# Attention stage of a two-layer block: the order of mask matmuls, splits, joins and maxima on three engines

## The chip, the cores and the metric

One core of one Trainium2 chip runs the whole program. The metric is the device time of one execution in microseconds (us). TensorE (PE, with its weight loads as PEld), VectorE (DVE), ScalarE (ACT), GpSimd (POOL) and the DMA queue (SP) run side by side, each works through its own list of instructions in order, and they wait for each other through semaphores.

## The reference

The program computes two pre-norm layers on 16 sequences of 256 tokens with 128 features: causal attention with 16 heads, a mixture of 8 experts, a delta-rule attention and a feed-forward part with blockwise FP4 weights and inputs. The change lies in the first of these four:

```python
xh = x.reshape(b, t, h, c)                       # 16 heads of 8 features
scale = d ** (-0.25)
q = einsum('bthc,oc->btho', xh, Wq) * scale
k = einsum('bthc,oc->btho', xh, Wk) * scale
v = einsum('bthc,oc->btho', xh, Wv)
scores = einsum('bihc,bjhc->bhij', q, k)
scores = where(j > i, -inf, scores)
attn = softmax(scores, axis=-1)
y = einsum('bhij,bjhc->bihc', attn, v).reshape(b, t, d)
return y @ Wu.T + bu
```

## The kernel before

The attention stage goes through the 16 sequences (`b`), and in each through four groups of four heads (`g`). One such group is called a phase here, numbered `n = 4 b + g`, so there are 64 of them. Each head `r` of a group has a bank of PSUM, banks 2 to 5. For each head the kernel computes the scores twice: once as S, of which DVE takes the maximum of every row (`maxima`, line 684, one TENSOR_REDUCE for a head), and once transposed, as S^T with the maximum folded into the operands, of which ACT takes the exponential (`exponents`, line 606). The two uses share the head's bank, so the bank goes through mask, S, maxima, mask, S^T, exponentials, and around again. The masks are matmuls of a constant: `mask_max` (line 411) ahead of S, `mask_t` (line 416) ahead of S^T.

In phase n PE issues two bursts (`burst`). The first (`s = 0`) has S^T of phase n for the heads 2 and 3 (banks 4 and 5) and S of phase n+2 for the heads 0 and 1 (banks 2 and 3). The second (`s = 1`) has them the other way round. In a burst, L432 and L435 are S^T, L421 is S. Each mask_max waits until the exponentials of its bank are taken (`p_ready`), each mask_t until the maximum of its bank is taken (`max_done`). In the first burst of phase n that is the maximum of phase n+1 for heads 2 and 3, in the second the maximum of phase n+2 for heads 0 and 1. Between the bursts PE multiplies the probabilities of the phase before with v (`outputs`, lines 455 and 459) and transposes the maxima (`turn_max`, line 442). Behind the second burst it projects q and k of the group four phases ahead (`project_qk`, line 407), and then it does one of the steps that finish the sequence before (`turn_outputs`, `turn_y`, `unify`: lines 469, 475, 483).

The projection goes through bank 1. ACT reads the bank (`split`, lines 599 and 600) and DVE combines it with what ACT wrote (`join`, lines 676 and 678, operands `att_qs` and `att_ks`). Only then is `qk_ready` raised, for which the next projection waits.

In a phase DVE does, in this order: `tops` (line 691), the join of phase n+3, the maxima of heads 0 and 1, `with_max` (line 696, which puts the maxima into the operand of S^T), the tail, the maxima of heads 2 and 3. The tail depends on g: with g = 0 the residual add and its statistics (lines 715 and 122) from sequence 2 on, with g = 1 and 2 a reciprocal and a product (`divide`, lines 702 and 703), with g = 3 a copy of y (line 709); these three from sequence 1 on. ACT does the exponentials of heads 2 and 3, those of heads 0 and 1, and then the split of phase n+4; in the phases with g = 0 and 2 it also stores outputs and v. The order is written out by hand in the functions called `phase`.

Of the kernel before, what the change touches and what calls it, by code (L numbers as in the profile page):

```python
# [16 lines left out]
B, T, D = 16, 256, 128  # L17
# [4 lines left out]
G = 4  # L22
R = H // G
# [72 lines left out]
def build(nc, t):  # L96
    ctx = ExitStack()
    with ctx:
# [179 lines left out]
        with s:  # L278
# [112 lines left out]
            with nc.Block() as block:  # L391
                @block.tensor
                def _(pe):
# [20 lines left out]
                    def mask_t(r):  # L414
                        out = bank[A_BANK + r][:, :].rearrange("p (w j) -> p w j", w=2)[:, :, 0:P]
                        pe.matmul(out, identb[:, :], maskT[:, :, :], start=True, stop=False, skip_group_check=True)
# [69 lines left out]
                    def burst(n, par, g, s, ahead, last):  # L486


                        max_of, t_of = PAIRS[s], PAIRS[1 - s]
                        nextpar, nextg = (par, g + 2) if g + 2 < G else (1 - par, g - 2)  # L490
                        if ahead:
                            for r in max_of:
                                if s == 1:
                                    pe.wait_ge(p_ready, n * R + (TURN[r] + 1))
                                elif known(n, 0):
                                    pe.wait_ge(max_done, R + r + 1)
                                else:
                                    pe.wait_ge(p_ready, n * R + (TURN[r] + 1 - R))
                                mask_max(r)
                            if s == 0:  # L500
                                pe.wait_ge(qk_ready, n + 3)
                        for r in t_of:
                            if s == 0 and not last:
                                pe.wait_ge(max_done, n * R + (R + r + 1))
                            elif ahead:
                                pe.wait_ge(max_done, n * R + (2 * R + r + 1))
                            else:
                                pe.wait_ge(p_ready, n * R + (TURN[r] - R + 1))
                            mask_t(r)
                        if s == 0:  # L510
                            pe.wait_ge(qm_ready, n + 1)
                        for step in range(2):
                            for r in t_of:
                                scores_t(par, g, r, step)
                            if ahead:
                                for r in max_of:
                                    scores(nextpar, nextg, r, step)

                    def phase(b, par, _=None):
                        first, final = known(b, 0), known(b, B - 1)  # L520
                        for g in range(G):
                            n = b * G + g
                            ahead = not (final and g + 2 >= G)
                            burst(n, par, g, 0, ahead, final and g == G - 1)
                            if g:
                                outputs(b, par, g - 1)
                            elif not first:
                                outputs(b - 1, 1 - par, G - 1)
                            if not (final and g == G - 1):
                                if g == 1 and not final:  # L530
                                    pe.wait_ge(vt_ready, b + 2)
                                elif g == 3 and not final:
                                    pe.wait_ge(va_ready, b + 2)
                                turn_max(n + 1, (g + 1) % G)
                            burst(n, par, g, 1, ahead, final and g == G - 1)
                            if not final:
                                pe.wait_ge(qk_ready, n + 4)
                                project_qk(b + 1, g)
                                if g == 0:
                                    pe.wait_ge(qm_ready, n + 2)  # L540
                                    project_v(b + 1)
                                elif g == 2:
                                    pe.wait_ge(qm_ready, n + 2)
                                    turn_v(b + 1)
                            if not first:
                                if g < 2:
                                    turn_outputs(b - 1, g)
                                elif g == 2:
                                    turn_y(b - 1)
                                else:  # L550
                                    unify(b - 1)

                    pe.wait_ge(zero, 3)
                    project_v(0)
# [20 lines left out]
                    project_qk(0, 3)  # L575
                    sequences(pe, phase)
                    outputs(B - 1, 1, G - 1)
                    turn_outputs(B - 1, 0)
                    turn_outputs(B - 1, 1)
                    turn_y(B - 1)  # L580
# [3 lines left out]
                def _(act):  # L584
                    def store_v(b):
                        act.wait_ge(v_full, b + 1)
                        act.activation(vT[:, :], bank[0][:, 0:T], ACT.Identity).then_inc(vt_ready, 1)
# [28 lines left out]
                    def phase(b, par, _=None):  # L616
                        first, final = known(b, 0), known(b, B - 1)
                        for g in range(G):
                            n = b * G + g
                            after(act, p_used, n - 1)  # L620
                            exponents(n, g, PAIRS[1])
                            if g == 0 and not first:
                                store_outputs(b - 1, 1)
                            elif g == 2:
                                store_outputs(b, 0)
                            exponents(n, g, PAIRS[0])
                            if not final:
                                split(n + 4, g)
                                if g == 0:
                                    store_v(b + 1)  # L630
                                elif g == 2:
                                    store_va(b + 1, 1 - par)

                    store_v(0)
# [1 line left out]
                    split(1, 1)  # L636
                    store_va(0, 0)
                    split(2, 2)
                    split(3, 3)
                    sequences(act, phase)  # L640
                    store_outputs(B - 1, 1)

# [26 lines left out]
                def _(dve):  # L669
# [50 lines left out]
                    def phase(b, par, loop=None):  # L720
                        first, final = known(b, 0), known(b, B - 1)
                        for g in range(G):
# [2 lines left out]
                            ahead = not (final and g >= 2)  # L725
                            if more:
                                tops(n + 1, (g + 1) % G)
                            if not final or g == 0:
                                join(n + 3, par if g == 0 else 1 - par, (g + 3) % G)
                            if ahead:  # L730
                                for r in PAIRS[0]:
                                    maxima(n + 2, (g + 2) % G, r)
                            if more:
                                with_max(n + 1, par if g < G - 1 else 1 - par, (g + 1) % G)
                            if g == 0:
# [1313 lines left out]
```

## Time and profile before

| what | value |
|---|---|
| time, median of 3 runs | 1319.76 us (1318.41 to 1322.3) |
| the profiled execution | 1322.3 us, of which the span of the trace is 1320.5 us |
| PE, weight loads (PEld), DVE, ACT, POOL: busy share of the span | 86%, 65%, 81%, 62%, 8% |
| attention stage, from the first S^T to the last maximum | about 49 to 340 us of the span |

The span is the time from the first to the last instruction in the trace. A busy share is an average over stages; matmuls are pipelined and their ends are modelled, so a PE that is busy all the time may still stand for short times. In the rows, "idle before <-X" is how long the engine had nothing to do before the row and whose result ended that.

### The profile page before, as it was taken

To read this page: it belongs to the slowest core of one execution; us is meant where nothing else is said; L and a number is where in the kernel's file an instruction comes from. 1 tells how busy PE (TensorE), PEld (TensorE's weight loads), DVE (VectorE), ACT (ScalarE), POOL (GpSimd) and SP (SyncE) were. 2 spreads that over 40 slices of the span, in tenths; PEclk is the share of its full clock that TensorE was granted. 3 is DMA by queue.
4 is the path that set the end of the run, shared out by engine and by line. 5 is a ranking of instruction groups with operands and counts; after the bars stand their busy time and mean duration, and the time that the engine had idled before them with its cause. 6 is when DMAs were issued, how large, how long until landed. Compare 5 with 4: busy or idle time off the path is not lost. (4 is left out here: it accounts for less than half of the span.)

```text
span 1320.5 us, 20358 instructions
## 1 busy us (share of the span) xinstructions
PE 1135.7 (86%) x6939; PEld 864.1 (65%) x6939; DVE 1071.1 (81%) x3043; ACT 817.2 (62%) x1525; POOL 101.5 (8%) x261
## 2 busy tenths in 40 slices
PE   2899999999787799999999977969988888556686
PEld 2466666666576577888888864538877777444565
DVE  7678888888647669787787774879999999969996
ACT  3466666666557698999999976735444444226341
POOL 0111111111012100000000000000000000001331
PEclk9999999999869999999999996979999999878896
DMA  6000000000000023111112100000000000000001
GB/s 208 1 2 1 1 2 2 2 2 1 1 0 1 1 75 109 54 48 49 45 48 62 49 24 0 1 0 1 1 1 1 1 1 1 1 18 0 17 17 32
DMA packets 22488, 29.11 MB, mean 22 GB/s; under 512 B 1729, under 2 KB 11697, under 8 KB 22385
## 3 DMA queue, kind: packets, MB, share of 16 engines
q1 hardware_dynamic: 22384, 27.82, 6.9%
q8 instruction: 55, 0.90, 0.3%
q14 instruction: 49, 0.39, 0.1%
HBM read 25.01 MB, written 2.80 MB: 21 GB/s over the span
## 5 line engine op out<-in xcount | busy, mean ns | idle before, releaser
L1125 DVE TENSOR_TENSOR ffn_hl<-ffn_hid,ffn_hh 128x512 fp32r<-128x512 f32 x256 | 172.9, 689 | 82.2 <-ACT ffn_hh L1066 80.0
L1058 ACT ACTIVATE ffn_hid<-bank,ffn_b1T 128x512 f32<-128x512 f32 x256 | 175.9, 687 | 30.9 <-PE bank L964 23.6
L1648 ACT ACTIVATE delta_kwq<-bank 128x512 f32<-128x512 f32 x192 | 107.1, 605 | 121.9 <-DVE delta_corr L1678 82.5
L606 ACT ACTIVATE att_prob<-bank 128x384 f32<-128x384 f32 x256 | 111.6, 488 | 92.0 <-PE bank L435 91.9
L1066 ACT ACTIVATE ffn_hh<-ffn_hid 128x512 fp32r<-128x512 f32 x256 | 161.9, 632 | 8.2
L684 DVE TENSOR_REDUCE att_mx<-bank 128x3 f32<-128x384 f32 x256 | 130.1, 551 | 8.0 <-PE bank L421 7.0
L1595 PE MATMUL bank<-delta_kq,delta_sel 128*128 128x256 f32 x512 | 116.2, 381 | 0.0
L962 PE MATMUL bank<-ffn_xh,ffn_w1h 128*128 128x512 f32 x256 | 105.7, 413 | 0.0
L1595 PEld LDWEIGHTS bank<-delta_kq,delta_sel 128*128 128x128 f32 x512 | 96.2, 190 | 12.5
L980 PE MATMUL bank<-ffn_hh,ffn_w2h 128*128 128x512 f32 x256 | 100.5, 392 | 2.9 <-DVE ffnw_w1n L1159 2.5
L963 PE MATMUL bank<-ffn_xh,ffn_w1l 128*128 128x512 f32 x256 | 101.9, 398 | 0.0
L964 PE MATMUL bank<-ffn_xl,ffn_w1h 128*128 128x512 f32 x256 | 101.4, 396 | 0.0
L981 PE MATMUL bank<-ffn_hh,ffn_w2l 128*128 128x512 f32 x256 | 101.1, 395 | 0.0
L982 PE MATMUL bank<-ffn_hl,ffn_w2h 128*128 128x512 f32 x256 | 100.8, 394 | 0.0
L1605 PE MATMUL bank<-delta_mkq,const 128*128 128x256 f32 x256 | 64.5, 409 | 38.0 <-DVE delta_corr L1678 38.0
L1957 POOL TENSOR_TENSOR fp_hid<-fp_silu,fp_up 128x352 f32<-128x352 f32 x32 | 34.3, 1089 | 809.4 <-ACT fp_up L1886 757.2
L1704 DVE TENSOR_TENSOR delta_mkq<-delta_state,delta_kwq 128x512 f32<-128x512 f32 x128 | 82.3, 684 | 9.9 <-ACT delta_kwq L1648 9.9
L1605 PEld LDWEIGHTS bank<-delta_mkq,const 128*128 128x128 f32 x256 | 51.0, 204 | 51.0 <-DVE delta_corr L1678 43.7
L407 PE MATMUL bank<-xnT,att_wqk 128*128 128x256 f32 x256 | 74.0, 412 | 1.9 <-DVE att_ks L678 1.9
L676 DVE SCALAR_TENSOR_TENSOR att_qs<-bank,const,att_tmp 128x256 fp32r<-128x256 f32 x64 | 31.0, 484 | 49.2 <-ACT att_tmp L600 49.2
L1595 PE MATMUL bank<-delta_wu,delta_sel 128*128 128x256 f32 x256 | 60.2, 390 | 8.7 <-PEq L1373 8.7
L421 PE MATMUL bank<-att_ks,att_qs 24*128 24x256 f32 x512 | 63.5, 331 | 0.0
(240 smaller groups left out, 2476.3 us busy)
## 6 DMA issues: line engine op xcount, KB each, us to landing
ffnw_w1n<-gates SPq DMA_DIRECT2D x64, 256.0 KB, 3.2
x<-in_L_attn_x SPq DMA_DIRECT2D x4, 512.0 KB, 6.4
ffnw_w2n<-in_L_ffn_w SPq DMA_DIRECT2D x1, 2048.0 KB
out_x<-x SPq DMA_DIRECT2D x8, 256.0 KB, 2.2
fp4w<-ffnw_w2n SPq DMA_DIRECT2D x1, 560.0 KB, 3.1
const<-in_const SPq DMA_DIRECT2D x1, 400.0 KB
fp_wgn<-fp4w SPq DMA_DIRECT2D x1, 384.0 KB, 3.1
ffnw_w2n<-in_L_ffn_w_down SPq DMA_DIRECT2D x1, 176.0 KB, 4.2
```

The source lines that it names most:

```text
L606: act.activation(prob[:, g % 2, r, :], bank[A_BANK + r][:, 0:3 * P], ACT.Exp).then_inc(p_ready, 1)
L684: dve.tensor_reduce(mx[:, :, g * R + r], bank[A_BANK + r][:, 0:3 * P].rearrange("p (k j) -> p k j", k=3), AX.X, ALU.max).then_inc(max_done, 1)
L962: pe.matmul(out, w1h[:, n, :], xhs, start=True, stop=False)
L963: pe.matmul(out, w1l[:, n, :], xhs, start=False, stop=False)
L964: pe.matmul(out, w1h[:, n, :], xls, start=False, stop=True).then_inc(h_full, 1)
L981: pe.matmul(out, w2l[:, n, :], hh[:, n % 4, :], start=False, stop=False)
L1058: act.activation(hid[:, n % 4, :], bank[n % 4][:, :], ACT.Gelu_apprx_tanh, bias=b1T[:, n:n + 1]).then_inc(hid_ready, 1)
L1066: act.activation(hh[:, n % 4, :], hid[:, n % 4, :], ACT.Identity).then_inc(hh_ready, 1)
L1125: dve.tensor_tensor(hl[:, n % 4, :], hid[:, n % 4, :], hh[:, n % 4, :].bitcast(F32), ALU.subtract).then_inc(hl_ready, 1)
L1595: last = pe.matmul(bank[RING[m % EARLY]][:, j * NBT:(j + 1) * NBT], sel[:, 2 * (m % 4) + j, :], rows, start=True, stop=True)
L1605: pe.matmul(bank[4][:, 0:NBT], ident, rows[:, e], start=(e == 0), stop=False, skip_group_check=True)
L1648: act.activation(to[:, e:e + 2], bank[RING[m % EARLY]][:, :].rearrange("p (e m b) -> p e m b", e=2, b=B), ACT.Identity).then_inc(spread_in, 1)
```

## The change

Five pieces of order change, all in the attention stage.

In a burst, mask_t now stands ahead of mask_max, and the wait for `qk_ready` behind both. On PE the step that finishes the sequence before stands ahead of the second burst instead of behind the projection, and unify has moved on by one phase. On ACT the split of phase n+3 stands between the two pairs of exponentials of phase n; before, the split of phase n+4 stood at the end. On ACT too, the store of outputs and that of v are rearranged. On DVE the maxima of heads 0 and 1 stand ahead of the join.

```diff
 # burst (PE)
                         max_of, t_of = PAIRS[s], PAIRS[1 - s]
+                        for r in t_of:
+                            if s == 0 and not last:
+                                pe.wait_ge(max_done, n * R + (R + r + 1))
+                            elif ahead:
+                                pe.wait_ge(max_done, n * R + (2 * R + r + 1))
+                            else:
+                                pe.wait_ge(p_ready, n * R + (TURN[r] - R + 1))
+                            mask_t(r)
                         if ahead:
                             for r in max_of:
...
                                 mask_max(r)
                             if s == 0:
                                 pe.wait_ge(qk_ready, n + 3)
-                        for r in t_of:
...
-                            mask_t(r)
 # phase (PE)
                                 turn_max(n + 1, (g + 1) % G)
+                            if g == 0:
+                                if b_after(b, 2):
+                                    unify(b - 2)
+                            elif not first:
+                                if g < 3:
+                                    turn_outputs(b - 1, g - 1)
+                                else:
+                                    turn_y(b - 1)
                             burst(n, par, g, 1, ahead, final and g == G - 1)
...
-                            if not first:
-                                if g < 2:
-                                    turn_outputs(b - 1, g)
-                                elif g == 2:
-                                    turn_y(b - 1)
-                                else:
-                                    unify(b - 1)
 # after the last phase (PE)
                     outputs(B - 1, 1, G - 1)
+                    unify(B - 2)
 # phase (ACT)
                             exponents(n, g, PAIRS[1])
+                            if not final or g == 0:
+                                split(n + 3, (g + 3) % G)
+                            exponents(n, g, PAIRS[0])
                             if g == 0 and not first:
                                 store_outputs(b - 1, 1)
+                            if g == 0 and not final:
+                                store_v(b + 1)
                             elif g == 2:
                                 store_outputs(b, 0)
-                            exponents(n, g, PAIRS[0])
-                            if not final:
-                                split(n + 4, g)
-                                if g == 0:
-                                    store_v(b + 1)
-                                elif g == 2:
+                                if not final:
                                     store_va(b + 1, 1 - par)
 # ahead of the first phase (ACT)
                     split(2, 2)
-                    split(3, 3)
 # phase (DVE)
                                 tops(n + 1, (g + 1) % G)
-                            if not final or g == 0:
-                                join(n + 3, par if g == 0 else 1 - par, (g + 3) % G)
                             if ahead:
                                 for r in PAIRS[0]:
                                     maxima(n + 2, (g + 2) % G, r)
+                            if not final or g == 0:
+                                join(n + 3, par if g == 0 else 1 - par, (g + 3) % G)
```

The three places that the prediction speaks of, in a phase with g = 3 in the middle of the stage. ACT first, before the change; `att_prob` is the exponentials of the head in that bank, `att_tmp` the split:

```order
L606 ACTIVATE att_prob<-bank4 128x384 [waits att_st_full,att_p_used]
L606 ACTIVATE att_prob<-bank5 128x384 [waits att_st_full]
L606 ACTIVATE att_prob<-bank2 128x384 [waits att_st_full]
L606 ACTIVATE att_prob<-bank3 128x384 [waits att_st_full]
L599 ACTIVATE att_tmp<-bank1,const 128x256 [waits att_qk_ready,att_qk_full]
L600 ACTIVATE att_tmp<-bank1,const 128x256
```

The same stretch of ACT after it (the lines of the file have moved on by two):

```order
L608 ACTIVATE att_prob<-bank4 128x384 [waits att_st_full,att_p_used]
L608 ACTIVATE att_prob<-bank5 128x384 [waits att_st_full]
L601 ACTIVATE att_tmp<-bank1,const 128x256 [waits att_qk_ready,att_qk_full]
L602 ACTIVATE att_tmp<-bank1,const 128x256
L608 ACTIVATE att_prob<-bank2 128x384 [waits att_st_full]
L608 ACTIVATE att_prob<-bank3 128x384 [waits att_st_full]
```

The split now stands behind the exponentials of banks 4 and 5 and ahead of those of banks 2 and 3. DVE in the same phase, before the change, from tops to the second pair of maxima; `att_mx` from a bank is a maximum, `att_qs` and `att_ks` the join, `att_qm` with_max, `att_ynT` the tail:

```order
L691 TENSOR_TENSOR att_mx<-att_mx 128x4 [waits att_max_done]
L676 SCALAR_TENSOR_TENSOR att_qs<-bank1,const,att_tmp 128x256 [waits att_st_full,att_part]
L678 SCALAR_TENSOR_TENSOR att_ks<-bank1,const,att_tmp 128x256
L684 TENSOR_REDUCE att_mx<-bank2 128x3 [waits att_s_full]
L684 TENSOR_REDUCE att_mx<-bank3 128x3 [waits att_s_full]
L696 TENSOR_TENSOR att_qm<-bank0,att_qs 128x256 [waits att_st_full,att_mt_full]
L709 COPY att_ynT<-bank7 128x256 [waits att_yt_full]
L684 TENSOR_REDUCE att_mx<-bank4 128x3 [waits att_s_full]
L684 TENSOR_REDUCE att_mx<-bank5 128x3 [waits att_s_full]
```

The same stretch of DVE after it:

```order
L692 TENSOR_TENSOR att_mx<-att_mx 128x4 [waits att_max_done]
L685 TENSOR_REDUCE att_mx<-bank2 128x3 [waits att_s_full]
L685 TENSOR_REDUCE att_mx<-bank3 128x3 [waits att_s_full]
L677 SCALAR_TENSOR_TENSOR att_qs<-bank1,const,att_tmp 128x256 [waits att_st_full,att_part]
L679 SCALAR_TENSOR_TENSOR att_ks<-bank1,const,att_tmp 128x256
L697 TENSOR_TENSOR att_qm<-bank0,att_qs 128x256 [waits att_st_full,att_mt_full]
L710 COPY att_ynT<-bank7 128x256 [waits att_yt_full]
L685 TENSOR_REDUCE att_mx<-bank4 128x3 [waits att_s_full]
L685 TENSOR_REDUCE att_mx<-bank5 128x3 [waits att_s_full]
```

The join (`att_qs`, `att_ks`, waiting for `att_part`, the split) has moved behind the maxima of banks 2 and 3 and stays ahead of those of banks 4 and 5. PE at the head of a first burst, before the change; `att_maskS` is mask_max, `att_maskT` mask_t:

```order
L411 MATMUL bank2<-att_maskS,att_identb 128x256 [waits att_p_ready]
L411 MATMUL bank3<-att_maskS,att_identb 128x256 [waits att_p_ready]
L416 MATMUL bank4<-att_maskT,att_identb 128x2x128 [waits att_max_done,att_qk_ready]
L416 MATMUL bank5<-att_maskT,att_identb 128x2x128 [waits att_max_done]
L432 MATMUL bank4<-att_qm,att_ks 128x256 [waits att_qm_ready]
```

The same place of PE after it:

```order
L416 MATMUL bank4<-att_maskT,att_identb 128x2x128 [waits att_max_done]
L416 MATMUL bank5<-att_maskT,att_identb 128x2x128 [waits att_max_done]
L411 MATMUL bank2<-att_maskS,att_identb 128x256 [waits att_p_ready]
L411 MATMUL bank3<-att_maskS,att_identb 128x256 [waits att_p_ready]
L432 MATMUL bank4<-att_qm,att_ks 128x256 [waits att_qm_ready,att_qk_ready]
```

The pair that waits for the maxima of banks 4 and 5 is now the first of the burst, and the wait for the join (`qk_ready`) stands at L432.

## Rows read from the trace of the kernel before

**Rows 1.** The page: busy time of each engine, its share of the span, and instructions.
```profile
PE 1135.7 (86%) x6939; PEld 864.1 (65%) x6939; DVE 1071.1 (81%) x3043; ACT 817.2 (62%) x1525; POOL 101.5 (8%) x261
```

**Rows 2.** Stages: length; busy PE, PEld, DVE, ACT, POOL (instructions); clock; DMA, GB/s.
```profile
45.00:50.00 5.00, 4.16 (x33) 2.38 (x31) 4.82 (x13) 2.32 (x6) 1.43 (x5) 1.00 0.00 0
150.00:200.00 50.00, 49.30 (x534) 33.46 (x537) 40.57 (x106) 32.45 (x75) 8.03 (x36) 1.00 0.01 2
345.00:350.00 5.00, 2.61 (x28) 1.45 (x28) 2.01 (x7) 1.17 (x3) 0.00 (x0) 1.00 0.00 0
350.00:355.00 5.00, 1.45 (x9) 0.96 (x8) 3.31 (x27) 1.93 (x4) 0.00 (x0) 0.67 0.00 0
```

**Rows 3.** Waits from 60 to 340 us: total, times, longest one.
```profile
PEld bank L416 <- DVE att_mx L684: 18.3, 51, 0.4
...
DVE att_qs L676 <- ACT att_tmp L600: 40.5, 58, 0.7
...
ACT att_prob L606 <- PE bank L435: 86.8, 117, 1.6
```

**Rows 4.** Timeline of one phase (g = 0) and its neighbours: start, length, engine, instruction.
```profile
199.31 0.38 PE L411 MATMUL bank<-att_maskS,att_identb 128*128 128x256 bf16 x2
...
199.84 0.38 PE L432 MATMUL bank<-att_qm,att_ks 26*128 26x256 f32 x2
...
200.03 0.48 DVE L676 SCALAR_TENSOR_TENSOR att_qs<-bank,const,att_tmp 128x256 fp32r<-128x256 f32 x1 [0.74 <-ACT att_tmp L600]
...
200.43 0.47 DVE L678 SCALAR_TENSOR_TENSOR att_ks<-bank,const,att_tmp 128x256 fp32r<-128x256 f32 x1
200.44 0.87 ACT L606 ACTIVATE att_prob<-bank 128x384 f32<-128x384 f32 x2 [0.44 <-PE bank L435]
...
200.82 1.01 DVE L684 TENSOR_REDUCE att_mx<-bank 128x3 f32<-128x384 f32 x2
...
201.19 0.60 ACT L613 ACTIVATE att_usb<-bank 128x512 f32<-128x512 f32 x1
...
201.75 0.41 DVE L696 TENSOR_TENSOR att_qm<-bank,att_qs 128x256 fp32r<-128x256 f32 x1
201.89 0.10 PEld L416 LDWEIGHTS bank<-att_maskT,att_identb 128*128 128x128 bf16 x1 [0.36 <-DVE att_mx L684]
202.08 0.41 DVE L715 TENSOR_TENSOR x<-bank,x 128x256 f32<-128x256 f32 x1
...
202.10 0.39 PE L432 MATMUL bank<-att_qm,att_ks 26*128 26x256 f32 x2
...
202.54 1.13 PE L407 MATMUL bank<-xnT,att_wqk 128*128 128x256 f32 x4
...
202.93 1.00 DVE L684 TENSOR_REDUCE att_mx<-bank 128x3 f32<-128x384 f32 x2
...
203.71 0.47 ACT L599 ACTIVATE att_tmp<-bank,const 128x256 fp32r<-128x256 f32 x1 [0.20 <-PE bank L407]
...
204.67 0.48 DVE L676 SCALAR_TENSOR_TENSOR att_qs<-bank,const,att_tmp 128x256 fp32r<-128x256 f32 x1 [0.54 <-ACT att_tmp L600]
...
204.91 0.38 PE L432 MATMUL bank<-att_qm,att_ks 26*128 26x256 f32 x2
...
209.30 0.38 PE L432 MATMUL bank<-att_qm,att_ks 26*128 26x256 f32 x2
```

**Rows 5.** Timeline: the tails of phases with g = 3 and g = 2.
```profile
197.43 0.41 DVE L709 COPY att_ynT<-bank 128x256 f32<-128x256 f32 x1
...
211.55 0.25 DVE L702 RECIPROCAL att_rden<-bank 128x16 f32<-128x16 f32 x1
...
212.18 1.02 DVE L684 TENSOR_REDUCE att_mx<-bank 128x3 f32<-128x384 f32 x2
```

**Rows 6.** Timeline: the first burst of phase 1 and that of phase 61.
```profile
54.61 0.38 PE L432 MATMUL bank<-att_qm,att_ks 26*128 26x256 f32 x2
...
335.50 0.39 PE L432 MATMUL bank<-att_qm,att_ks 26*128 26x256 f32 x2
```

More of the change, by code:

```diff
@@ L501, in burst @@
                                 pe.wait_ge(qk_ready, n + 3)
-                        for r in t_of:
[L503 to L506, printed above, removed]
-                            else:
-                                pe.wait_ge(p_ready, n * R + (TURN[r] - R + 1))
-                            mask_t(r)
                         if s == 0:
@@ L544, in phase @@
                                     turn_v(b + 1)
-                            if not first:
-                                if g < 2:
-                                    turn_outputs(b - 1, g)
-                                elif g == 2:
-                                    turn_y(b - 1)
-                                else:
-                                    unify(b - 1)
                     pe.wait_ge(zero, 3)
```

## The prediction

> **What bounds the kernel now.** The page comes first: PE is the busiest engine, 1135.7 of 1320.5 us [rows 1]. The change touches only the attention stage, so the stages view comes second: in a steady stretch of that stage PE is busy for 49.30 of 50 us at the full clock (1.00, that is 2.4 GHz), DVE for 40.57, ACT for 32.45 [rows 2]. Read alone, that says PE has nothing left to give. The waits come third. In 280 us of this stage the only real stall of PE is the second mask_t matmul of a burst (L416), held by a maximum (L684) 51 times, 18.3 us in all; DVE waits 40.5 us for the split of ACT (L599, L600) ahead of its join (L676), 58 times; ACT waits for scores [rows 3]. Fourth, the timeline of one phase shows how these belong together [rows 4]. The second burst stands at L416 until 201.89, because the pair of maxima that started at 200.82 is late; it is late because DVE stood before the join at 200.03 for ACT's split, and the split waits for the projection L407 that PE issues behind its second burst. So the kernel runs in a loop: second burst, projection, split, join, first pair of maxima, second burst of the next phase.
>
> How long is a phase? The first L432 of phase 1 starts at 54.61, that of phase 61 at 335.50: 280.89 us for 60 phases, 4.68 each [rows 6]. A phase in which PE never stalled took 209.30 - 204.91 = 4.39 [rows 4].
>
> **The change, part by part.** No matmul, activation or vector operation is added or dropped; all is order, and the price lies in who waits for whom.
>
> *DVE: first pair of maxima ahead of the join.* This cuts the old loop: the maxima of banks 2 and 3 can start when the first burst's scores are there, which is before 200.82, when DVE came free in the old order. The 18.3 us of stalls at L416 go. That is the gain.
>
> *PE: mask_t ahead of mask_max, transposes of the outputs ahead of the second burst.* The two mask_max matmuls no longer cover the time until the maxima arrive. In the second burst nothing is lost, since maxima come earlier there and the moved transposes lie in front. In the first burst mask_t waits for the other pair of maxima (banks 4 and 5), those at the end of DVE's phase; before, they began at 202.93 and were long done.
>
> *ACT: the split of phase n+3 between the two pairs of exponentials of phase n, instead of that of n+4 at the end of the phase.* Here is the price. Before, the split was issued a phase earlier and DVE waited for it 0.7 us at most [rows 3]. Now it stands behind the exponentials of banks 4 and 5, and these wait for the first burst of the same phase. DVE takes its instructions in order, so behind the waiting join stand with_max, the tail of the phase (residual add, division or the copy of y) and the second pair of maxima. For that pair waits mask_t of the next first burst. This closes a new loop inside one phase, each piece of which the trace shows:
>
> - first L432 to the first exponential: 200.44 - 199.84 = 0.60
> - two exponentials, start to the next start on ACT: 201.19 - 200.44 = 0.75
> - split, start to the join's start: 204.67 - 203.71 = 0.96
> - join, start to the next start on DVE: 200.82 - 200.03 = 0.79
> - with_max, start to next start: 202.08 - 201.75 = 0.33
> - the tail: add with its statistics 202.93 - 202.08 = 0.85 [rows 4]; division 212.18 - 211.55 = 0.63; copy of y at most its own 0.41 [rows 5]. By group of heads 0, 1, 2, 3: 0.85, 0.63, 0.63, 0.41, together 2.52
> - pair of maxima, start to end: 1.02 (L684 at 212.18) [rows 5]
> - its end to the weight load of the second mask_t: 200.82 + 1.01 = 201.83 to 201.89, so 0.06
> - from there over two mask_max to L432. Bounds: 0.21 with no mask between (201.89 to 202.10) plus two masks at 0.11 makes 0.43; in the first burst of before the second mask begins a weight load at about 0.53 ahead of L432 (199.31 to 199.84, where the row gives the first mask's matmul, which starts with the second one's load). I take the middle, 0.48, as neither row has this wait and these masks at once.
>
> Without a tail the loop is 0.60 + 0.75 + 0.96 + 0.79 + 0.33 + 1.02 + 0.06 + 0.48 = 4.99, say 5.0; with tails 5.85, 5.63, 5.63 and 5.41, so 22.52 for a sequence of four phases. [rows 4, 5] That is above PE's own 4.39 and above the 4.68 of now: PE will stand at mask_t in each first burst. The moved work on PE and the earlier first maxima lie inside this wait and give nothing.
>
> One more wait appears, in front of the projection L407: it needs the join, which ends 0.60 + 0.75 + 0.96 + 0.40 + 0.48 = 3.19 after L432 (the join's second half starts 0.40 after the first and takes 0.47). PE gets there about 2.7 after L432 (202.54 - 199.84), so it stands some 0.5 us. From L407 to the next L432 PE takes at most 204.91 - 202.54 = 2.37, and that includes the transposes that now lie elsewhere; 3.19 + 2.37 = 5.56 is below the 5.85 of that same phase. So it is hidden in the loop above. [rows 4]
>
> *The sum.* Phases 1 to 60 all have a join. Sequence 0 has no tail: 3 x 5.0 = 15.0. Sequence 1 has no add: 22.52 - 0.85 = 21.67. Sequences 2 to 14: 13 x 22.52 = 292.76. The first phase of sequence 15: 5.85. Together 335.3 against 280.9: +54.4. Phase 0 pays the same difference once, about +0.6. The last three phases have no join, keep their time, and the last projection of y (unify), now behind the last phase, costs less than 1 us. I take +55. The profiled execution took 1322.3 (its span of 1320.5 and 1.8 around it), which makes 1377; it was 2.5 above the median of the three runs, so the forecast is 1375.
>
> *A rule on the other side.* The row shows one repeated gap on the busiest engine, 18.3 us [rows 3]. The Trainium skill (Perfetto Trace Analysis, Optimization Strategy) says to look for the gaps of the most contended engine, find what it waits for, and make that start or finish sooner; this change does just that for the gap that the trace shows, and by the rule alone the sum would be -18 instead of +55. The loop is why I don't go by it: the rule's gap closes and another opens.
>
> **The rivals.**
>
> *Faster: the new loop doesn't bind and PE runs without stalls.* Place: mask_t of the first burst. It decides if the second pair of maxima still arrives before PE comes to it, that is if the loop is at most 4.4 instead of 5.0 to 5.85. For it: PE at 49.30 of 50 looks like the bound [rows 2], and the stall of L416 is real. Against it: the loop's pieces are read from single instructions on engines that work in order, and the code gives no way round. Time: 1322.3 - 18.3 = 1304, less 2.5: 1301.5.
>
> *Far slower: the clock falls.* PE would be busy 4.4 of 5.6 us, 78%, with two pauses a phase. The trace has PE at 4.16 of 5 us with the clock at 1.00, and even at 2.61 of 5; it fell to 0.67 in the next stretch, with 1.45 of 5, after which it stood at the lower level [rows 2]. So 78% speaks against a fall, though pauses of this rhythm aren't in the trace. At the lower level (1.2 GHz) PE's own 4.39 becomes at most 8.8, which then binds; a quarter of the phases at that level would add 15 x (8.8 - 5.6) = 48: some 1423. The Trainium skill (TensorE: Matmul & The Clock Gate, HAM oscillation) tells of kernels whose clock drops anew in each pause between groups of matmuls; no row here shows that in attention.
>
> *Slower by less: part of the loop overlaps.* If a piece that I count whole runs beside another (say the tail of 0.63, because the pair of maxima doesn't have to stand behind it in time), a phase takes 5.0 and the sum is 60 x 0.32 = +19: 1339. Against it: DVE's order has the tail before the pair.
>
> **How the numbers follow.** The forecast has 84 in 100, faster 6, clock 6, overlap 4. The forecast's own spread: mask term 0.43 to 0.53 is 60 x 0.05 = 3 us either way; nine hand-overs, each perhaps 0.03 off, together up to 0.27 a phase, 16 us either way; so 1358 to 1395, which leaves out the three rivals and the edges. About 0.3% (4 us) is what a measurement of this kernel can tell from no change. Faster 0.06 is the first rival; the same 0.03 is taken from the faster and overlap cases ending near zero; slower 0.91 is the rest.
>
> **What would show it.** In the profile after: the time from L432 to L432 of a first burst near 5.6 on average, longest in the phase with the add; mask_t of the first burst (L416) waiting for L684 about 1 us nearly every phase, some 50 us or more in all; the idle time before the join (L676) on DVE still there and behind the split that follows the exponentials; no stall left in the second burst; the clock at 1.00. The prediction is wrong if PE's busy share in this stage stays at 98%, if first-burst L416 doesn't wait, or if the stage is longer because of a lower clock.

## The result and the profile after

The changed kernel takes 1373.12 us (median of 4 runs, 1372.36 to 1374.12; eight executions in all lie between 1365.09 and 1374.28) against 1321.03 us for the kernel before: a ratio of 1.0384, 95% interval 1.0351 to 1.0419. It is 52 us slower; 55 had been forecast. The profiled execution took 1372.5 us with a span of 1370.7.

The page first, the same line as in [rows 1]: TensorE is busy 15 us longer in a span that is 50 us longer.

```profile
PE 1150.5 (84%) x6939; PEld 859.7 (63%) x6939; DVE 1069.5 (78%) x3043; ACT 813.8 (59%) x1525; POOL 101.4 (7%) x261
```

The stages view of the steady stretch, columns as in [rows 2]. TensorE was busy there for 49.30 of 50 us and is now for 44.60, still at the full clock:

```profile
150.00:200.00 50.00, 44.60 (x467) 27.52 (x469) 34.33 (x89) 26.55 (x62) 7.47 (x33) 1.00 0.00 1
```

The waits from 60 to 390 us, columns as in [rows 3] (total, times, longest; L685 was L684, L677 and L679 were L676 and L678, L602 was L600):

```profile
PEld bank L416 <- DVE att_mx L685: 47.1, 118, 2.1
PEld bank L407 <- DVE att_ks L679: 32.9, 58, 0.8
...
DVE att_qs L677 <- ACT att_tmp L602: 40.8, 59, 0.7
```

The wait of mask_t (L416) for the maxima went from 18.3 us in 51 pieces to 47.1 in 118, two for each phase, one for each of its two matmuls in the first burst; the longest, 2.1, stands at the stage's end. The wait of the projection L407 for the join is new, 32.9 us. DVE stands before the join as long as it did.

One phase of the timeline, with g = 1 and so with a division as its tail, from a first burst to the next:

```profile
205.21 0.39 PE L432 MATMUL bank<-att_qm,att_ks 26*128 26x256 f32 x2
...
205.81 0.87 ACT L608 ACTIVATE att_prob<-bank 128x384 f32<-128x384 f32 x2 [1.15 <-PE bank L435]
205.81 1.02 DVE L685 TENSOR_REDUCE att_mx<-bank 128x3 f32<-128x384 f32 x2 [0.90 <-PE bank L421]
...
206.56 0.48 ACT L601 ACTIVATE att_tmp<-bank,const 128x256 fp32r<-128x256 f32 x1
...
207.13 0.38 PE L416 MATMUL bank<-att_maskT,att_identb 128*128 128x256 bf16 x2
...
207.53 0.48 DVE L677 SCALAR_TENSOR_TENSOR att_qs<-bank,const,att_tmp 128x256 fp32r<-128x256 f32 x1 [0.69 <-ACT att_tmp L602]
...
208.32 0.41 DVE L697 TENSOR_TENSOR att_qm<-bank,att_qs 128x256 fp32r<-128x256 f32 x1
208.46 0.73 PEld L407 LDWEIGHTS bank<-xnT,att_wqk 128*128 128x128 f32 x4 [0.50 <-DVE att_ks L679]
...
208.65 0.25 DVE L703 RECIPROCAL att_rden<-bank 128x16 f32<-128x16 f32 x1
...
209.14 1.01 DVE L685 TENSOR_REDUCE att_mx<-bank 128x3 f32<-128x384 f32 x2
209.75 0.10 PEld L416 LDWEIGHTS bank<-att_maskT,att_identb 128*128 128x128 bf16 x1 [0.56 <-DVE att_mx L685]
...
210.21 0.10 PEld L416 LDWEIGHTS bank<-att_maskT,att_identb 128*128 128x128 bf16 x1 [0.37 <-DVE att_mx L685]
...
210.65 0.39 PE L432 MATMUL bank<-att_qm,att_ks 26*128 26x256 f32 x2
```

Read it as a chain, each row's start against the next: S^T at 205.21, exponentials 205.81, split 206.56, join 207.53, with_max 208.32, division 208.65, second maxima 209.14, their end 210.15, mask_t 210.21, S^T of the next phase 210.65. Together 5.44: at each step the row starts as soon as its engine is free or as the row before it in the chain has ended. The first maxima start at 205.81, at once, and the second burst's mask_t at 207.13 waits for nothing: the old stall is gone.

### The profile page after: what moved, and what is told of

Same layout as the page of the kernel before. It is cut to its first block and busy times, and to the rows that moved or that the text cites. A ratio compares the mean times of both kernels' runs of the same rounds, so it can differ in the third digit from the quotient of the medians.

```text
span 1370.7 us, 20358 instructions
## 1 busy us (share of the span) xinstructions
PE 1150.5 (84%) x6939; PEld 859.7 (63%) x6939; DVE 1069.5 (78%) x3043; ACT 813.8 (59%) x1525; POOL 101.4 (7%) x261
## 5 line engine op out<-in xcount | busy, mean ns | idle before, releaser
L685 DVE TENSOR_REDUCE att_mx<-bank 128x3 f32<-128x384 f32 x256 | 130.1, 551 | 56.7 <-PE bank L421 56.7
L1596 PEld LDWEIGHTS bank<-delta_kq,delta_sel 128*128 128x128 f32 x512 | 96.2, 190 | 12.5
L407 PE MATMUL bank<-xnT,att_wqk 128*128 128x256 f32 x256 | 73.5, 410 | 24.1 <-DVE att_ks L679 24.1
L416 PE MATMUL bank<-att_maskT,att_identb 128*128 128x256 bf16 x256 | 60.7, 279 | 17.1 <-DVE att_mx L685 15.8
L407 PEld LDWEIGHTS bank<-xnT,att_wqk 128*128 128x128 f32 x256 | 44.1, 192 | 40.7 <-DVE att_ks L679 37.0
L677 DVE SCALAR_TENSOR_TENSOR att_qs<-bank,const,att_tmp 128x256 fp32r<-128x256 f32 x64 | 31.0, 484 | 48.3 <-ACT att_tmp L602 48.3
```

The lines of the kernel that those rows point to most:

```text
L407: last = pe.matmul(bank[1][:, k * T:(k + 1) * T], wqk[:, k, g, :], xs, start=True, stop=True)
L685: dve.tensor_reduce(mx[:, :, g * R + r], bank[A_BANK + r][:, 0:3 * P].rearrange("p (k j) -> p k j", k=3), AX.X, ALU.max).then_inc(max_done, 1)
L1596: last = pe.matmul(bank[RING[m % EARLY]][:, j * NBT:(j + 1) * NBT], sel[:, 2 * (m % 4) + j, :], rows, start=True, stop=True)
```

## The experiments

Theory 1: the split behind the exponentials, with the join ahead of the second maxima, closes a loop inside one phase, and this loop is the whole loss. The rival: TensorE's new order (mask_t ahead of its cover, transposes ahead of the second burst) costs it.

**One engine's order undone, ScalarE.** The edit, on the changed kernel:

```diff
                             exponents(n, g, PAIRS[1])
-                            if not final or g == 0:
-                                split(n + 3, (g + 3) % G)
...
                             exponents(n, g, PAIRS[0])
...
+                            if not final:
+                                split(n + 4, g)
...
                     split(2, 2)
+                    split(3, 3)
```

(and its stores of outputs and of v where they had been)

> The changed kernel with ScalarE's order of before (split of phase n+4 behind both pairs of exponentials, stores as before); TensorE and VectorE keep the new order. Theory 1 (the split behind the exponentials closes the loop): the join is ready when VectorE comes to it, the loop shrinks to L432, first maxima, join, with_max, tail, second maxima, mask_t: 0.60+0.93+0.79+0.33+1.02+0.06+0.44 = 4.17 and tails of 0.85, 0.49, 0.49, 0.33, so 18.84 for a sequence against 18.76 of the kernel before: 1322 to 1326 us. Rival (TensorE's new order, mask_t ahead of its cover and transposes ahead of the second burst, costs the time): stays near 1373 us.

Measured: 1320.89 us, ratio to before 0.999 (0.9976 to 1.0004), 1 us below the expected range. First bursts in its timeline, three phases of 4.65, 4.49 and 5.00 where 4.66, 4.50 and 5.02 were expected:

```profile
208.15 0.38 PE L432 MATMUL bank<-att_qm,att_ks 26*128 26x256 f32 x2
...
212.80 0.39 PE L432 MATMUL bank<-att_qm,att_ks 26*128 26x256 f32 x2
...
217.29 0.38 PE L432 MATMUL bank<-att_qm,att_ks 26*128 26x256 f32 x2
...
222.29 0.38 PE L432 MATMUL bank<-att_qm,att_ks 26*128 26x256 f32 x2
```

The rival falls as the cause of the 52 us: with TensorE's new order in place and the split back, the loss is gone. But nothing is won either. The loop that is left (first maxima, join, tail, second maxima) is as long as the one it replaced: phases 1 to 60 take 280.28 us in this trace and 280.89 in that of before. What TensorE's order costs by itself is a run further down. The stores of ScalarE moved in the same edit as the split. They aren't the cause: in the changed kernel the phases with g = 1 and 3 have no store and take 5.44 and 5.27, which is the loop.

**ScalarE's order alone**, the kernel before with this edit and the stores moved:

```diff
                             exponents(n, g, PAIRS[1])
+                            if not final or g == 0:
+                                split(n + 3, (g + 3) % G)
...
                             exponents(n, g, PAIRS[0])
...
-                            if not final:
-                                split(n + 4, g)
...
                     split(2, 2)
-                    split(3, 3)
```

> The kernel before with ScalarE's new order alone. Theory 1: the join, still first on VectorE, now waits for the split behind the exponentials, and both pairs of maxima stand behind it. Loop 0.60+0.75+0.96+0.79+0.93+0.33+1.02+0.06+0.21 = 5.65 and tails, with the second burst's scores as a floor of 6.28: about 25.3 for a sequence against 18.76: 1410 to 1422 us, slower than the changed kernel. Rival (TensorE's order costs the time, the split is harmless): 1321 us.

Measured: 1490.29 us, ratio 1.1287 (1.125 to 1.1323). The direction is theory 1's; the size was missed, by 68 us from the upper end of the range. First the timeline of two phases, of an execution that took 1500.05 us:

```profile
205.26 0.38 PE L432 MATMUL bank<-att_qm,att_ks 26*128 26x256 f32 x2
...
207.58 0.48 DVE L675 SCALAR_TENSOR_TENSOR att_qs<-bank,const,att_tmp 128x256 fp32r<-128x256 f32 x1 [2.88 <-ACT att_tmp L600]
...
208.37 1.01 DVE L683 TENSOR_REDUCE att_mx<-bank 128x3 f32<-128x384 f32 x2
208.97 0.10 PEld L416 LDWEIGHTS bank<-att_maskT,att_identb 128*128 128x128 bf16 x1 [2.10 <-DVE att_mx L683]
...
209.66 0.39 PE L432 MATMUL bank<-att_qm,att_ks 26*128 26x256 f32 x2
...
212.63 0.38 PE L432 MATMUL bank<-att_qm,att_ks 26*128 26x256 f32 x2
...
217.03 0.39 PE L432 MATMUL bank<-att_qm,att_ks 26*128 26x256 f32 x2
...
219.40 0.38 PE L432 MATMUL bank<-att_qm,att_ks 26*128 26x256 f32 x2
```

Then the stages view of two stretches of it (the clock is the number behind the five engines):

```profile
60.00:100.00 40.00, 31.35 (x210) 18.96 (x211) 17.07 (x42) 13.13 (x31) 3.41 (x16) 0.69 0.00 1
100.00:150.00 50.00, 36.10 (x351) 22.80 (x349) 26.16 (x69) 20.53 (x49) 4.63 (x20) 0.94 0.00 1
```

The join starts 2.32 behind L432, the second burst at 209.66, 4.40 behind it. From there to the next first burst it takes 2.97 and 2.37 (209.66 to 212.63, 217.03 to 219.40): TensorE's own work of that half, projection and transposes. I had put only 1.89 there, that of the second maxima. Phases of 7.37 and 6.77 come out. A sequence at the full clock has one of the first and three of the second, 27.68 us against the 18.7 of before, which is 134 us in 15 sequences. The rest goes with the clock: phases 1 to 60 took 452.8 us in this execution and not 15 x 27.68 = 415, and the phases that are longer, 7.7 to 9.8 us, stand in the stretches where the granted clock has a mean below 1 (0.69 and 0.94 in the two shown), so part of the matmuls runs at 1.2 GHz. In front of the second burst the weight load of mask_t waits 2.1 us in one piece.

**VectorE's order alone**, the kernel before with this edit:

```diff
                                 tops(n + 1, (g + 1) % G)
-                            if not final or g == 0:
-                                join(n + 3, par if g == 0 else 1 - par, (g + 3) % G)
                             if ahead:
                                 for r in PAIRS[0]:
                                     maxima(n + 2, (g + 2) % G, r)
+                            if not final or g == 0:
+                                join(n + 3, par if g == 0 else 1 - par, (g + 3) % G)
```

> The kernel before with VectorE's new order alone (first maxima ahead of the join). Theory 1: the stall of 18 us at mask_t of the second burst goes; what is left is the loop L432, first maxima, join, with_max, tail, second maxima, mask_t: 0.60+0.93+0.79+0.33+1.02+0.06+0.21 = 3.94 and tails, 17.9 for a sequence against 18.76, near TensorE's own 17.6: 1306 to 1311 us. Rival (the join comes later, so the projection that waits for it stalls and takes the gain back): 1321 us.

Measured: 1309.48 us, ratio 0.9917 (0.9892 to 0.9943): 13 us faster than before by the medians, 8 to 14 by the interval, and within the expected range. Its stages view and the waits of the weight loads in the steady part:

```profile
60.00:330.00 270.00, 269.06 (x3018) 185.00 (x3014) 222.16 (x591) 182.14 (x417) 43.15 (x195) 1.00 0.01 2
```

```profile
PEld bank L407 <- DVE att_ks L678: 4.0, 26, 0.2
...
PEld bank L416 <- DVE att_mx L684: 0.3, 1, 0.3
```

TensorE is busy for 269.06 of 270 us. The stall at mask_t fell to 0.3 us (17.1 in the same stretch of before); the join comes later and the projection waits for it, but for 4.0 us in all. (The profiled execution of this run took 1319.1 us, above its median, with the clock at 0.65 and 0.67 from 50 to 60 us; the stretch shown is at 1.00.)

**TensorE's order alone**, the kernel before with mask_t ahead of mask_max and the finishing steps ahead of the second burst:

```diff
+                        for r in t_of:
...
+                            mask_t(r)
                         if ahead:
...
                                 mask_max(r)
...
-                            mask_t(r)
...
+                                if g < 3:
+                                    turn_outputs(b - 1, g - 1)
+                                else:
+                                    turn_y(b - 1)
                             burst(n, par, g, 1, ahead, final and g == G - 1)
```

> The kernel before with TensorE's new order alone. Theory 1: the old loop (second burst, projection, split, join, first maxima) stays, and mask_t loses its cover of two mask matmuls, 0.22 us, in each phase: 0.44+0.44+1.17+0.96+0.79+1.02+0.06 = 4.88 in each of 60 phases against 4.68: 1330 to 1336 us. Rival (this order carries the slowdown): near 1373 us.

Measured: 1334.44 us, ratio 1.0091 (1.0059 to 1.0122). Second bursts in its timeline, 4.86 apart where 4.88 was expected:

```profile
206.53 0.39 PE L432 MATMUL bank<-att_qm,att_ks 26*128 26x256 f32 x2
...
211.39 0.39 PE L432 MATMUL bank<-att_qm,att_ks 26*128 26x256 f32 x2
...
216.26 0.39 PE L432 MATMUL bank<-att_qm,att_ks 26*128 26x256 f32 x2
```

The order costs 12 us on its own, 8 to 16 by the interval. The size is that of the cover that mask_max gave. Its two edits ran together here; the other one, the finishing steps ahead of the second burst, costs nothing in the last run below (1310.3 us, against 1309.5 of VectorE's order alone).

**The tail taken off the loop**, the changed kernel with `add`, `divide` and `store_y` moved behind the second maxima on VectorE:

```diff
                                 with_max(n + 1, par if g < G - 1 else 1 - par, (g + 1) % G)
+                            if ahead:
+                                for r in PAIRS[1]:
+                                    maxima(n + 2, (g + 2) % G, r)
                             if g == 0:
...
                                     store_y(b - 1)
-                            if ahead:
-                                for r in PAIRS[1]:
-                                    maxima(n + 2, (g + 2) % G, r)
```

> The changed kernel with VectorE's tail (add, division, copy of y) moved behind the second pair of maxima. Theory 1: the tail lies on the loop, so it goes from it and a phase takes 4.95, or 5.1 where the projection of v or its transposes follow the projection: about 20.0 for a sequence against 21.8 measured in the changed kernel: 1343 to 1349 us. Rival (the second pair of maxima waits for something else, so that the tail runs beside it): 1373 us.

Measured: 1340.96 us, ratio 1.0161 (1.0142 to 1.0181). Its first bursts, phases of 5.18 (with the projection of v), 4.94 and 4.97:

```profile
208.45 0.38 PE L432 MATMUL bank<-att_qm,att_ks 26*128 26x256 f32 x2
...
213.63 0.38 PE L432 MATMUL bank<-att_qm,att_ks 26*128 26x256 f32 x2
...
218.57 0.38 PE L432 MATMUL bank<-att_qm,att_ks 26*128 26x256 f32 x2
...
223.54 0.38 PE L432 MATMUL bank<-att_qm,att_ks 26*128 26x256 f32 x2
```

The tail did lie on the loop. A sequence takes 20.03 us instead of 21.93, so 1.90 of the 2.16 that its four tails take together are gone; most of the rest stays in the phase with the projection of v (5.18 against 4.95). Over phases 1 to 60 that makes 26.8 us in the two traces (327.05 to 300.29). The medians lie 32 us apart; the profiled execution of this run took 1344.76, 4 above its median. The median is 2 us below what was expected, and where these come from isn't shown.

**TensorE's order undone**, the changed kernel with TensorE's two edits taken back; in a burst:

```diff
-                            mask_t(r)
                         if ahead:
                             for r in max_of:
...
                                 mask_max(r)
...
+                            mask_t(r)
```

> The changed kernel with TensorE's order of before; ScalarE and VectorE keep the new order. Theory 1: the loop stays, with mask_t closer to L432 by two mask matmuls (0.21 instead of 0.44), a phase of 5.2 instead of 5.45: 1357 to 1363 us. Rival (the three orders only work together, so the split without TensorE's order costs as much as in the run with the split alone): above 1400 us.

Measured: 1360.62 us, ratio 1.0301 (1.0283 to 1.0318). A phase with division takes 5.21:

```profile
207.76 0.38 PE L432 MATMUL bank<-att_qm,att_ks 26*128 26x256 f32 x2
...
212.97 0.39 PE L432 MATMUL bank<-att_qm,att_ks 26*128 26x256 f32 x2
```

**VectorE's order undone**, the changed kernel with the join ahead of both pairs of maxima:

```diff
+                            if not final or g == 0:
+                                join(n + 3, par if g == 0 else 1 - par, (g + 3) % G)
                             if ahead:
                                 for r in PAIRS[0]:
                                     maxima(n + 2, (g + 2) % G, r)
-                            if not final or g == 0:
-                                join(n + 3, par if g == 0 else 1 - par, (g + 3) % G)
```

> The changed kernel with VectorE's order of before (join ahead of both pairs of maxima). Theory 1, with what the run of the split alone showed: the second burst stands behind split, join and first maxima, and TensorE's second half or the second maxima follow on it: 0.60+0.75+0.96+0.79+1.02+0.06+0.44 = 4.62 to the second burst and 2.12 to the next first one, 6.7 to 6.9 a phase: 1446 us at the full clock, up to 1490 us if the clock falls as it did there. Rival (with TensorE's new order the split is harmless): near 1335 us.

Measured: 1492.06 us, ratio 1.1285 (1.1266 to 1.1305), 2 us above the range; the mean granted clock was 0.74 from 60 to 100 us. With it all eight combinations of the three orders have been run (medians; the kernel before stood at 1321 to 1322 in each group of runs):

| order of TensorE | ScalarE before, VectorE before | ScalarE before, VectorE new | ScalarE new, VectorE before | ScalarE new, VectorE new |
|---|---|---|---|---|
| before | 1321 | 1309.5 | 1490.3 | 1360.6 |
| new | 1334.4 | 1320.9 | 1492.1 | 1373.1 |

ScalarE's order costs 51 to 52 us with VectorE's new order (1309.5 to 1360.6, 1320.9 to 1373.1), and 158 to 169 without it. TensorE's costs 11 to 13 in three of the four pairs and 2 in the fourth. VectorE's is the only one that wins on its own.

**Toward a better version.** VectorE's edit with two more: the tail behind the second maxima, and TensorE's finishing steps one phase later at their old place (behind the projection):

```diff
-                            if not first:
-                                if g < 2:
-                                    turn_outputs(b - 1, g)
-                                elif g == 2:
+                            if g == 0:
+                                if b_after(b, 2):
+                                    unify(b - 2)
+                            elif not first:
+                                if g < 3:
+                                    turn_outputs(b - 1, g - 1)
+                                else:
                                     turn_y(b - 1)
-                                else:
-                                    unify(b - 1)
```

> The kernel before with three edits: first maxima ahead of the join, the tail behind the second maxima, and TensorE's finishing steps one phase later at their old place behind the projection. Theory 1: the run with the maxima ahead of the join alone left TensorE busy for 269 of 270 us with 4 us of waits before the projection; these go: 1304 to 1308 us, 1 to 5 below that run. Rival (TensorE's own work is all that is left): the same as that run, 1309 us.

Measured: 1334.93 us, ratio 1.0126 (1.0101 to 1.0151). Missed: 25 us slower than VectorE's edit alone. Its waits on ScalarE and on the weight loads show why:

```profile
ACT att_usb L615 <- PE bank L469: 40.3, 14, 2.9
```

```profile
PEld bank L411 <- ACT att_prob L608: 23.3, 29, 1.4
```

ScalarE's store of outputs (L615) stands between the two pairs of exponentials in the phase with g = 2 and needs the transposes of the sequence before. I had moved these past it without looking who waits for them: 14 waits of 2.9 us, and mask_max (L411) then waits for the exponentials behind. So I put the steps ahead of the second burst, as the changed kernel has them:

```diff
+                            if g == 0:
+                                if b_after(b, 2):
+                                    unify(b - 2)
+                            elif not first:
+                                if g < 3:
+                                    turn_outputs(b - 1, g - 1)
+                                else:
+                                    turn_y(b - 1)
                             burst(n, par, g, 1, ahead, final and g == G - 1)
...
-                            if g == 0:
-                                if b_after(b, 2):
-                                    unify(b - 2)
-                            elif not first:
-                                if g < 3:
-                                    turn_outputs(b - 1, g - 1)
-                                else:
-                                    turn_y(b - 1)
```

> The run with join, tail and later finishing steps, with these steps ahead of the second burst as in the changed kernel, so that ScalarE's store of outputs, which there waited 2.9 us between the two pairs of exponentials for the transposes, finds them done. Theory 1 (that wait was the whole loss of that run): TensorE bound again, 1304 to 1310 us. Rival (the late tail or the shifted steps cost by themselves): near 1335 us.

Measured: 1310.31 us, ratio 0.9909 (0.9889 to 0.9928), 0.3 above the expected range. The 25 us came back, and the waits of L615 for the transposes are down to 0.7 us at most, so that wait was their cause. From 60 to 330 us:

```profile
60.00:330.00 270.00, 268.10 (x3026) 183.71 (x3025) 220.63 (x590) 182.97 (x419) 43.09 (x195) 1.00 0.01 2
```

TensorE is busy for 268.10 of 270 us, and the time is that of VectorE's edit alone within the intervals. So VectorE's edit alone is the version to keep: two pieces of code change places, and it beats both kernels.

## Why the prediction was right, and where not

*The mechanism: shown.* The loop through exponentials, split, join, tail and second maxima binds. It is seen as a closed chain in the timeline, the loss goes when the split goes back (52 us), and it gets smaller when the tail (32 us) or the masks (12.5 us) are taken from the loop.

*Its pieces.* Eight were read right to 0.01: 0.60, 0.75, 0.97, 0.79, 0.33, 1.01, 0.06 and the tail with the add, 0.85 (202.86 to 203.71). The others were too long. The division tail was put at 0.63 and takes 0.49 (208.65 to 209.14): in [rows 5] the maxima behind it started at 212.18, 0.60 after their scores at 211.58 (the row below), the same distance as from 205.21 to 205.81 above, where the maxima waited for their scores. So a wait was in my number. The copy of y was put at 0.41 and takes 0.33 (219.52 to 219.85). The mask term, taken at 0.48 between 0.43 and 0.53, is 0.44, near the lower end. The row of those scores, from the kernel before:

```profile
211.58 0.38 PE L421 MATMUL bank<-att_ks,att_qs 24*128 24x256 f32 x2
```

These are the rows of the first bursts of phases 1 and 61, as in [rows 6]:

```profile
53.63 0.38 PE L432 MATMUL bank<-att_qm,att_ks 26*128 26x256 f32 x2
...
380.68 0.38 PE L432 MATMUL bank<-att_qm,att_ks 26*128 26x256 f32 x2
```

So phases 1 to 60 took 327.05 us and not 335.3; against 280.89 that is +46.2, where +54.4 had been forecast. With the pieces as measured (4.95 without a tail, 21.96 for a sequence) the prediction's own sum gives 327.2.

*The end of the stage: wrong by 3 to 4 us, the other way.* "The last three phases keep their time" and the late unify below 1 us. From the first burst of phase 61 to the next stage the kernel before needed 17.3 us (335.50 to the first statistics of the second layer norm at 352.8), the changed one 21.4 (380.68 to 402.1). The stages view of that place:

```profile
378.00:380.00 2.00, 0.22 (x1) 0.10 (x1) 1.97 (x7) 1.24 (x3) 0.00 (x0) 1.00 0.00 0
380.00:382.00 2.00, 1.82 (x26) 0.99 (x27) 1.07 (x4) 0.73 (x2) 0.54 (x3) 0.83 0.00 0
382.00:384.00 2.00, 2.00 (x18) 1.50 (x9) 0.77 (x3) 0.14 (x1) 0.00 (x0) 0.50 0.00 0
```

TensorE does almost nothing from 378 to 380, where the add and the second maxima are waited for and no projection is left to fill the time; then the clock stands at 0.50, that is 1.2 GHz, for part of the phase behind. The first half of phase 61 takes 4.02 us (380.68 to 384.70), and 2.44 in the run with the late tail, where the clock stayed at 1.00 there: some 1.6 of the 4.1 us. The remaining 2.5 weren't taken apart. The sum also had 0.6 more for phase 0; instead the first burst of phase 1 stands 1.0 us sooner. So 46.2 + 4.1 - 1.0 = 49.3 is what the stage grew by. That the forecast of 55 came this close to 52 was in part luck: its pieces were 8 us too long, and its end of the stage 3 to 4 too short.

*The waits.* Mask_t in the first burst: about 50 us forecast, 47.1 found. In front of the projection: some 0.5 a phase forecast and called hidden; found 32.9 us in 58 times, 0.57 each, and hidden, since with the tail off the loop the same wait stays (30.8 us in 54) and the time falls.

*The rivals.* TensorE without stalls, which is what the Trainium skill's rule gives (Perfetto Trace Analysis, Optimization Strategy: find the gap of the most contended engine and make what it waits for sooner): the trace agrees for the edit on VectorE, which does just this and wins 13 us; for the whole change it doesn't, as the edit on ScalarE made another dependency later. The clock: I argued from busy shares that 78% would hold it. The share came out higher, 44.60 of 50 or 89%, and in the steady stretch the clock held, so the argument wasn't put to the test there. At the end, and in both runs with ScalarE's order and VectorE's old one, it fell, in stretches where TensorE stood still for about 2 us in one piece; the last section shows that pauses of the same length also left it alone. The row on busy shares wasn't the one to ask. The overlap of the tail didn't occur, as the run with the late tail shows.

## What to carry to other kernels

When order moves on engines that work in order, write down for each wait the shortest way back to the same wait one turn later, and add up its pieces from the trace; in the changed kernel the longest of these loops was the time of a turn, although the busiest engine had been busy for 49.30 of 50 us. Count an engine's own work between two waits as a piece too: leaving it out is part of what made the forecast for ScalarE's order alone too low. When a change closes the visible gap, look whether it puts an instruction behind something that depends on the gap's own engine, as the split was put here. Here three edits came together, one worth -12 us and two that cost 51 and 12 beside it, and only running them apart could tell.

## What the runs showed of the hardware

The granted clock of TensorE fell in stretches with a pause in each phase, but not in all of them. In the run with ScalarE's order alone the weight load of mask_t waits up to 2.1 us once a phase, TensorE is busy for 72% of the stretch from 100 to 150 us (36.10 of 50), and the mean clock is 0.94 there and 0.69 from 60 to 100. From 205 to 240 us the longest of these waits is 2.1 us as well, the share is 71%, and the clock stays at 1.00:

```profile
205.00:240.00 35.00, 24.79 (x255) 15.78 (x254) 19.29 (x51) 15.37 (x36) 3.68 (x18) 1.00 0.00 1
```

In the changed kernel the pauses of a phase, 0.50, 0.56 and 0.37 in the one shown, left it at 1.00. And the same pauses can go either way. At 51 us the two weight loads of mask_max wait 0.79 and 0.29 us in the kernel before, where the clock is 1.00 from 50 to 60 us; they wait 0.79 and 0.28 in the profiled execution of VectorE's edit alone, where it is 0.65 from 50 to 55. What decides is not shown here. The Trainium skill (TensorE: Matmul & The Clock Gate, HAM oscillation) tells of a kernel whose clock falls anew in the pauses between its groups of matmuls; the stretch from 60 to 100 us agrees with that, and the one from 205 to 240 does not show it.
